# Layers of the last feed-forward network moved, tile by tile, into the batches of the second gather

## The diff under test

Before each item loop from the fourth batch on, VectorE takes one tile that was completed by the items merged so far (looked up in a table made on the device), divides by the sums of the heads, adds the residual and normalizes. TensorE turns the tile, and makes logits and first layers of it in the next batch, the second layers in the one after. The hidden layer goes to device memory (384 columns a tile). For this the residual stream goes to device memory first, its place in on-chip memory is used for weights and buffers, and each tile's row is read back. ScalarE weights 4 chunks of a batch and VectorE 12. The ring of result banks in PSUM goes from 4 to 3. Tiles left when the batches end go through a loop, one at a time. After a barrier the gates of all 49 tiles are found together, and gate products and third layers run over the 49 tiles.

```diff
+    x2_tiles = scratch("x2_tiles", (NT + 1, P, D), F32)
+    HID3 = P + a["eb3"].shape[0] * P // 2
+    hidden_tiles = scratch("hidden_tiles", (NT + 1, P, HID3), F32)
...
+                            loc.link(nc.vector.tensor_copy(of_batch[:], pair_end[:, SLOT0 - 1:z.NB - 1]))
+                            loc.link(nc.vector.tensor_tensor(
+                                done_at[:], of_tile[:].unsqueeze(1).to_broadcast([1, SLOTS2, NT - 1]),
+                                of_batch[:].unsqueeze(2).to_broadcast([1, SLOTS2, NT - 1]), ALU.is_le))
+                            loc.link(nc.vector.tensor_reduce(n_done[:], done_at[:], AX_X, ALU.add))
...
+                        slot_tiles()
                         with dve.Fori(1, n) as i:
...
-            SHARE = 6
+            SHARE = 4
...
+            Xf = X[:].rearrange("p t d -> p (t d)")
...
+            SC = of_x(NT + 1, FE).rearrange("p (t e) -> p t e", e=FE)
+            XI, T1, INX, HX = of_x(D), of_x(D), of_x(D), of_x(D)
+            S1 = of_x(HS, P).rearrange("p (b n) -> p b n", b=HS)
+            E1 = of_x(FE, P).rearrange("p (e n) -> p e n", e=FE)
+            ST = of_x(HID3)
+            RS, st6, mv, rs = of_x(HEADS), of_x(6), of_x(2), of_x(1)
+            eps = rstd
...
-                BANK, BANKS = 512, 4
+                BANK, BANKS = 512, 3
...
+                        def x_in(u, first=False):
+                            tile = slot_of(sp, u)
+                            if first:
+                                sp.wait_ge(s_x2, 16 * (XCH + 1))
+                            else:
+                                sp.wait_ge(s_xr, u + 0)
+                            sp.dma_start(XI, x2_tiles[tile].rearrange("a p d -> p (a d)")).then_inc(s_xi, 16)
+
+                        def hidden_out(n):
+                            tile = slot_of(sp, n - 1)
+                            sp.wait_ge(s_r2, n * N2)
+                            sp.dma_start(hidden_tiles[tile].rearrange("a p d -> p (a d)"), ST).then_inc(s_st, 16)
+
...
+                        for b in range(1, z.NB + 1):
+                            if b < z.NB:
+                                sp.wait_ge(s_max, b)
+                                load(b)
+                            if b == 2:
+                                weights()
+                            if b - 1 - SLOT0 >= 0:
+                                x_in(b - 1 - SLOT0, b - 1 == SLOT0)
+                            if b - 3 - SLOT0 >= 0:
+                                hidden_out(b - 2 - SLOT0)
+                        hidden_out(SLOTS2 - 1)
+                        with sp.Fori(SLOTS2, slots_until(sp)) as u:
+                            x_in(u)
+                            hidden_out(u)
+                        until = slots_until(sp)
+                        hidden_out(until)
+                        sp.wait_ge(s_st, until * 16 + 16)
+                        sp.sem_inc(s_seen, 1)
 
...
+                        def turn_in(u, first=False):
+                            pe.wait_ge(s_in, u + 1)
+                            if not first:
+                                pe.wait_ge(s_r1, u * N1)
+                            for m in range(KD):
+                                tr = nc.tensor.transpose(pX[:, m * P:(m + 1) * P], INX[:, m * P:(m + 1) * P], ident[:])
+                            tr.then_inc(s_turned, 1)
+
+                        def expert_one(e, o_):
+                            for m in range(KD):
+                                mm = nc.tensor.matmul(o_, eW1[:, m, e * P:(e + 1) * P], HX[:, m * P:(m + 1) * P],
+                                                      start=(m == 0), stop=(m == KD - 1))
+                            return mm
+
+                        def first_layers(u, first=False):
+                            pe.wait_ge(s_ht, u + 1)
+                            for m in range(KD):
+                                nc.tensor.matmul(GATE, HX[:, m * P:(m + 1) * P], gW[:, m, :], start=(m == 0),
+                                                 stop=(m == KD - 1))
+                            expert_one(2, pX[:, 0:P])
+                            expert_one(3, pX[:, P:2 * P]).then_inc(s_l1, 1)
+                            if not first:
+                                pe.wait_ge(s_r2, u * N2)
+                            for b in range(HS):
+                                for m in range(KD):
+                                    nc.tensor.matmul(pY[:, b * P:(b + 1) * P], sW1[:, m, b * P:(b + 1) * P],
+                                                     HX[:, m * P:(m + 1) * P], start=(m == 0), stop=(m == KD - 1))
+                            expert_one(0, pY[:, 2 * P:3 * P])
+                            expert_one(1, pY[:, 3 * P:4 * P]).then_inc(s_l1, 1)
+
...
+                        def second_layers(n):
+                            pe.wait_ge(s_r1, n * N1)
+                            for b in range(HS):
+                                nc.tensor.matmul(pY[:, 0:P], sW2[:, b, :], S1[:, b, :], start=(b == 0), stop=(b == HS - 1))
+                            for q in range(PAIRS):
+                                for half in range(2):
+                                    mm = nc.tensor.matmul(pY[half * H2:(half + 1) * H2, (1 + q) * P:(2 + q) * P],
+                                                          eW2[:, 2 * q + half, :], E1[:, 2 * q + half, :],
+                                                          start=True, stop=True)
+                            mm.then_inc(s_l2, 1)
+
+                        def slot_before(u):
+                            if u == 0:
+                                pe.wait_ge(s_w11, 16 * NLOAD)
+                            if u >= 0:
+                                turn_in(u, u == 0)
+                            if u >= 1:
+                                second_layers(u)
+
+                        def slot_after(u):
+                            if u >= 0:
+                                first_layers(u, u == 0)
...
+                            slot_before(b - 1 - SLOT0)
                             if ahead:
                                 turn_scores(b + 1, k + 1)
+                            slot_after(b - 1 - SLOT0)
...
+                        def last_items(b):
+                            slot_before(SLOTS2 - 1)
+                            slot_after(SLOTS2 - 1)
+                            items(span(pe, b), b)
...
+                        until = slots_until(pe)
+                        with pe.Fori(SLOTS2, until) as u:
+                            turn_in(u)
+                            second_layers(u)
+                            first_layers(u)
+                        second_layers(until)
...
+                        def slot_h(u, first=False):
+                            act.wait_ge(s_turned, u + 1)
+                            if not first:
+                                act.wait_ge(s_l1, u * 2)
+                            nc.scalar.activation(HX, pX[:, 0:D], ACT.Copy).then_inc(s_ht, 1)
+
+                        def root(u):
+                            act.wait_ge(s_var, u + 1)
+                            loc.link(nc.scalar.activation(rs, mv[:, 1:2], ACT.Ln, bias=eps[:, 0:1]))
+                            nc.scalar.activation(rs, rs, ACT.Exp, scale=-0.5).then_inc(s_rs, 1)
+
+                        def relu_second(n):
+                            act.wait_ge(s_l2, n + 0)
+                            act.wait_ge(s_st, n * 16)
+                            nc.scalar.activation(ST[:, 0:P], pY[:, 0:P], ACT.Relu, bias=sb2[:, 0:1]).then_inc(s_r2, 1)
+                            for q in range(PAIRS):
+                                at = slice((1 + q) * P, (2 + q) * P)
+                                nc.scalar.activation(ST[:, at], pY[:, at], ACT.Relu, bias=eb2p[:, q:q + 1]).then_inc(s_r2, 1)
+
+                        def relu_first(u, first=False):
+                            tile = slot_of(act, u)
+                            act.wait_ge(s_l1, u * 2 + 1)
+                            if not first:
+                                act.wait_ge(s_l2, u + 0)
+                            nc.scalar.activation(SC[:, tile, :], GATE.unsqueeze(1), ACT.Copy).then_inc(s_r1, 1)
+                            for e in (2, 3):
+                                nc.scalar.activation(E1[:, e], pX[:, (e - 2) * P:(e - 1) * P], ACT.Relu, bias=eb1[:, e:e + 1])\
+                                    .then_inc(s_r1, 1)
+                            act.wait_ge(s_l1, u * 2 + 2)
+                            for b in range(HS):
+                                nc.scalar.activation(S1[:, b], pY[:, b * P:(b + 1) * P], ACT.Relu, bias=sb1[:, b:b + 1])\
...
+                        def slot_early(u):
+                            if u == 0:
+                                act.wait_ge(s_w11, 16 * NLOAD)
+                                act.wait_ge(s_set, 1)
+                            if u >= 0:
+                                slot_h(u, u == 0)
...
```

(184 more changed lines are left out.)

583 lines of the change are left out of this document (178 added, 405 removed).

## The computation

```python
def _L1_gnn_ref(x, edge_index, W, a_src, a_dst):
    x_proj = (x @ W).reshape(n, H, D)                      # 8 heads x 32
    e = alpha_src[row] + alpha_dst[col]
    e_exp = jnp.exp(e - m[col])                            # m: segment_max(e, col)
    att = e_exp / (segment_sum(e_exp, col)[col] + 1e-16)
    return segment_sum(att[:, :, None] * x_proj[row], col).reshape(n, H * D)

def _L1_ffn_ref(x, sW1, sb1, sW2, sb2, sW3, sb3, eW1, eb1, eW2, eb2, eW3, eb3, gW, gb):
    all_out = _experts_mlp(x, ...)                         # 4 experts: 256 -> 128 -> 64 -> 256
    shared = _shared_mlp(x, ...)                           # 256 -> 256 -> 128 -> 256
    gates = jax.nn.softmax(x @ gW + gb, axis=-1)
    topv, topi = jax.lax.top_k(gates, 2)
    topw = jax.nn.softmax(topv, axis=-1)
    return shared + (selected experts weighted by topw)

x = x + _L1_gnn_ref(_layernorm(x), edge_index, ...)
x = x + _L1_ffn_ref(_layernorm(x)[None], ...)[0]
```

## The kernel as it stood

| What | Value |
|---|---|
| profiled execution | 3471.46 us, its span 3469.7 us |
| TensorE busy | 2724.2 us (79%) |
| VectorE busy | 1663.6 us (48%) |
| ScalarE busy | 1175.3 us (34%) |
| GpSimd busy | 1717.3 us (49%) |
| second gather, indirect transfers | 784, 946 ns each |

### Profiler output for the unedited kernel

One profiled execution on the slowest core, in us unless ns is written; L12 is line 12 of the kernel. 1 busy time (PEld: TensorE's weight loads), 2 busy tenths in 40 slices (PEclk: granted clock), 3 DMA queues, 4 the chain that ended last, 5 costly groups with the idle time before them and its releaser, 6 DMA issues. The chain is left out here.

```text
span 3469.7 us, 54568 instructions
## 1 busy us (share of the span) xinstructions
PE 2724.2 (79%) x12865; PEld 2232.6 (64%) x12866; DVE 1663.6 (48%) x4453; ACT 1175.3 (34%) x4242; POOL 1717.3 (49%) x1812
## 2 busy tenths in 40 slices
PE   1677788888886699999999554677776777667999
PEld 1556666666664588888888443555555555546998
DVE  5233445454546311111111465777777777766552
ACT  4000000000001122222222255566555665543565
POOL 2777777777771122222222127777777777710000
PEclk8898888898987799999999786888888888877999
DMA  6333333333331222212212354444444444310000
GB/s 211 105 105 112 115 110 110 109 111 111 109 111 37 79 86 65 91 68 90 93 67 86 107 168 111 110 110 109 110 109 110 110 110 110 105 43 10 21 23 25
DMA packets 157913, 328.20 MB, mean 95 GB/s; under 512 B 40279, under 2 KB 95640, under 8 KB 153608
## 3 DMA queue, kind: packets, MB, share of 16 engines
q0 software_dynamic: 85824, 236.38, 24.3%
q1 hardware_dynamic: 56444, 76.49, 6.6%
q10 hardware_dynamic: 15468, 13.35, 1.2%
HBM read 286.32 MB, written 41.86 MB: 95 GB/s over the span
## 5 line engine op out<-in xcount | busy, mean ns | idle before, releaser
L611 POOL DMA_INDIRECT G<-g_rows,srcT x784 | 741.7, 946 | 369.4 <-issue 229.4
L611 POOL DMA_INDIRECT G<-h_rows,srcT x784 | 752.0, 959 | 238.7 <-issue 237.8
L1798 PE MATMUL pS<-G,O 128*128 x2336 | 654.9, 447 | 37.6 <-issue 28.9
L804 PE MATMUL pS<-G,O 128*128 x2336 | 567.6, 407 | 123.5 <-SPq L791 74.9
L1798 PEld LDWEIGHTS pS<-G,O 128*128 128x128 f32 x2336 | 508.2, 220 | 185.1 <-issue 59.2
L804 PEld LDWEIGHTS pS<-G,O 128*128 128x128 f32 x2336 | 474.4, 205 | 213.2 <-issue 135.2
L1867 ACT ACTIVATE G<-G 128x32 f32<-128x32 f32 x2352 | 503.2, 307 | 0.0
L1465 ACT ACTIVATE HE<-pH,b1s 128x256 f32<-128x256 f32 x432 | 204.9, 474 | 584.2 <-PE pH L1427 584.2
L1427 PE MATMUL pH<-XT,w1s 128*128 128x256 f32 x1728 | 384.1, 381 | 1.8 <-SPq L1398 1.8
L1437 PE MATMUL pY<-w2s,HE 128*128 128x256 f32 x1728 | 381.9, 379 | 0.0
L1356 POOL DMA_INDIRECT y_rows<-YE,yidx x108 | 109.3, 1012 | 528.2 <-DVE YE L1492 511.8
(11 more groups left out here) (331 smaller groups left out, 3189.2 us busy)
## 6 DMA issues: line engine op xcount, KB each, us to landing
w1s<-in_W_dram SPq DMA_DIRECT2D x16, 1024.0 KB, 5.0
w2s<-in_W_dram SPq DMA_DIRECT2D x16, 1024.0 KB, 7.8
G<-h_rows,srcT POOLq DMA_INDIRECT x784, 2.8
Y<-y_rows SPq DMA_DIRECT2D x49, 256.0 KB, 4.3
G<-g_rows,srcT POOLq DMA_INDIRECT x784, 2.8
g_rows<-OUT SPq DMA_DIRECT2D x49, 132.0 KB, 2.3
h_rows<-ACC SPq DMA_DIRECT2D x7, 896.0 KB, 4.1
out_dram<-X SPq DMA_DIRECT2D x48, 128.0 KB
```

What stands on the lines that cost most here:

```text
L611: pool.indirect_dma_start(out=G[:, c % (ring * Q), 0:width], out_offset=None, in_=rows, in_offset=bass.IndirectOffsetOnAxis(ap=srcT[:, c:c ...
L804: mm = nc.tensor.matmul(pS[k][:, 0:W], O[:, k, q, :], G[:, bass.ds((s % R0) * Q + q, 1), :].rearrange("p a d -> p (a d)"), start=(q == 0), ...
L1798: mm = nc.tensor.matmul(pS[:, bass.ds((w % BANKS) * BANK, NR)], O[:, k, q, :], G[:, bass.ds((s % R) * Q + q, 1), 0:NR].rearrange("p a d -> ...
```

## Expected

VectorE and TensorE, 149.9 and 148.3 us busy in 200, were taken to have little room in the gather, the tail to be near TensorE's limit. Tail 175 us off, gather 115 on, net 60 off: 3408 us, range 3320 to 3490.

## Measured

The kernel now needs 0.99% more time.

The kernel after takes 3502.46 us (median of 4 runs, 3500.16 to 3508.96), the kernel before in the same comparison 3468.84 us. The ratio is 1.0099, 95% interval 1.0081 to 1.0116: about 34 us or 1% slower.

The account below looks back on a forecast made before the run.

Parts of the forecast that it names:

- a batch of the gather would grow by 2.5 us: Gather: a batch was put at 20.3 + 2.5 = 22.8 us, 115 us on over 46 batches.
- VectorE's wait of 2.4 us for TensorE: Gather, before the one-hot blocks: idle time of 2.4 us a batch, 117.6 us in all, would absorb part of added work.
- a busier TensorE: Gather: a denser TensorE should hold a better granted clock than 0.83.
- 3.5 us on VectorE: Gather, each of 46 batches: three passes of 0.42 us, subtraction, small linked steps and two more weighting chunks, together 3.5 us.
- 5.6 us on TensorE ahead of the items: Gather, each of 46 batches: layer work moved from the tail adds 5.6 us on TensorE before the items.
- The tail: From about 3100 us to the end: about 195 us in place of 370, so 175 us off.
- The prediction's way to slower: Gather: turned tile, both layers and items serial on TensorE, nothing absorbed, 4.8 us a batch, 3514 us; slower had 0.17.
- its gather of 221 us on: Gather in the slower case: a batch takes 4.8 us more, 221 us in all.
- The third layers: Tail: with gate products about 118 us of TensorE time, expected as 49 tiles at 2.6 us, 130 us.
- The leftover tiles: Tail: three tiles left after the batches, run serially at 12 us each.
- 20 + 36 had been put: Tail: a 20 us lead-in for the gates of all tiles, plus three leftover tiles serially at 12 us.

## Afterwards

### Why the prediction was wrong

**What failed.** The prediction said that a batch of the gather would grow by 2.5 us, 115 us in all, because VectorE's wait of 2.4 us for TensorE would absorb part of the added work and a busier TensorE would hold a better clock. The gather grew from 984.7 to 1228.3 us between its first and last merge: 243.6 us, 5.3 us for each of 46 batches. Neither help came: VectorE's idle time ahead of its one-hot blocks stayed (3.5 us a batch before, 3.6 after), and so did the granted clock of the stretch, 0.83. The added work was also put too low, at 3.5 us on VectorE, where 4.9 were measured, and at 5.6 us on TensorE ahead of the items, where the first item came 8.3 us later. The tail was right in direction, and with the growth of a batch at 5.3 the sum has the other sign.

The prediction's way to slower, 4.8 us a batch on TensorE's chain with nothing absorbed, and 3514 us, lies near what came. That is partly luck. Its tail of 175 us off was 36 us short, its gather of 221 us on was 23 us short, and the two nearly cancel. And its mechanism, TensorE's chain by itself, is only half of the cause: with nearly all layers left out on TensorE the gather fell by 44 of the 243.6 us.

**The main cause** is that the work on one tile in each batch (its slot) lengthened two chains at once that run side by side from the last merge of a batch to its next items. On TensorE the normalized tile, turning, second layers, scores and first layers stand in a row ahead of the items: in the batches compared, the first item came 2.2 us after the last merge before and 10.5 us after it now. On VectorE the slot and the additional chunks are 4.9 us. Neither chain explains it alone. With the first layers (and ScalarE's relus on them) only moved behind the items the gather fell by 32 us, with VectorE's division, residual and moments only left out by 8 us. With both it fell by 154 us, to 1074.7. The medians of the whole kernel say the same: 36 us, 4 us, and both together 151 us, 3351.14 us in place of 3502.46. So once VectorE's arithmetic is out, the place of the first layers is worth 1220.7 - 1074.7 = 146 us; once the first layers are out of the way, the arithmetic is worth 1196.7 - 1074.7 = 122 us.

**Absorption.** A wait of one engine for another absorbed work only as long as the other's chain stayed as it was. With the kernel before changed in two sizes only, 12 chunks on VectorE and 3 banks, VectorE's idle time ahead of the one-hot blocks shrank by the 0.5 us a batch that its weighting grew, and the kernel took 3465.23 us against 3469.80 without them. The prediction spent the same wait while TensorE's chain grew by 8 us.

**The clock.** The granted clock stayed at 0.83, and so did a gap of 5 to 6 us a batch in which TensorE waits for the merges. The layers took over the slow stretch behind it, at a granted clock of 0.52 in the batch read and 332 to 362 ns a matmul in place of 280 to 291, and the items became faster, 32 matmuls in 7.54 in place of 9.66 us at a granted clock of 1.00 in place of 0.79. That gain was smaller than the 8.3 us by which they began later. With the first layers moved into the gap the clock rose to 0.86, and with VectorE's arithmetic out as well to 0.90; the first layers then took 275 to 285 ns a matmul.

**The tail.** Predicted were 175 us off, 195 in place of 370. Measured from the last merge, 358.2 us became 146.9, 211.3 us off. The third layers took 82 us and not 130: the prediction summed the busy time of groups (118 us) and rounded up, but groups of matmuls overlap one another, and about 120 us of them (51.3, 30.2 and 38.4 of gate products) fit into a stretch of 82 us in which TensorE is busy 79.2 us. The leftover tiles took 13.9 us each, near the 12 that were put; from the last merge to the first operation on the gates it was 49 us, and the gates of all tiles took another 14 us, 63 us where 20 + 36 had been put.

**What stays open.** The best run here, with the first layers moved and VectorE's arithmetic out, still has a gather 90 us longer than before, 2.0 us a batch. VectorE still has the subtraction (0.41 us), the idle time ahead of it (0.6) and two more chunks (0.53) in that run, 1.5 us a batch by an estimate from these rows. Emptying the slot on TensorE and VectorE left the gather at 1128.8 us, and the trace of that run shows TensorE's items behind ScalarE's copy and relus for the slot. That this order, the look-ups, the remaining chunks or the smaller ring make up the rest was not tried. How much of the 154 us is the clock's and how much the shorter chains' was not separated either.

### What to carry to other kernels

When stages hand over to each other in every batch, follow the chain of each engine from one meeting point to the next, and add new work to each chain separately: here a wait was slack only while the chain it waited for stayed as it was. Then look where the engine stands idle: the same matmuls (logits and first layers of a tile) took 5.8 us ahead of the items, and 3.3 us in the gap behind them, where TensorE had been idle. If leaving work out gives nothing, leave it out together with the other piece before calling it harmless: 8 and 32 us alone were 154 us together.

### What the hardware showed that was not expected

- Leaving work out made other work slower. With TensorE's layers left out, 32 matmuls of the items took 10.13 us in place of 7.54 (434 ns each in place of 395 over 600 us); with the whole slot emptied the gather (1128.8 us) was longer than with all of TensorE's layers done, their first ones in the gap (1074.7 us, with VectorE's arithmetic out in both), at a granted clock of 0.80 against 0.90.
- Busy times of matmul groups can add up to far more than the time that they need: 51.3, 30.2 and 38.4 us, about 120 in all, in a stretch of 82 us.
- VectorE was idle for 1.1 us ahead of the slot's first operation and 0.6 us ahead of its last, the two places where it looks up the tile's number for an address: 40.0 us idle in 600 us beside 51.8 us of slot arithmetic. That the look-up is the cause is read from the code; no run shows it.
